# Gated delta rule block: a group's decay product placed after the first merge's copy, its inverse cut into pieces over chunks 2 to 6, and the transposing copy placed after the merge's copies

## The edit

Two lines change. INV_AT moves the pieces: before, slots 1 to 5 hold 1, 2, 3, 3 and 2 of them; now slots 2 to 6 hold 2, 2, 3, 3 and 1. And in SLOT the step `ntd` moves from behind the products to behind `y4`, and `xt` moves from ahead of `x4` to behind it.

```diff
-INV_AT = {1: {"vc": 0}, 2: {"va": 1, "vc": 2}, 3: {"va": 3, "vb": 4, "vc": 5}, 4: {"va": 6, "vb": 7, "vc": 8}, 5: {"va": 9, "vc": 10}}
+INV_AT = {2: {"va": 0, "vc": 1}, 3: {"va": 2, "vc": 3}, 4: {"va": 4, "vb": 5, "vc": 6}, 5: {"va": 7, "vb": 8, "vc": 9}, 6: {"va": 10}}
...
-        "J.nt", "A.ntd", "A.v0", "A.t1", "C.su", "F.hb", "A.tr0", "J.y4", "A.dm", "J.z", "F.c", "A.va", "A.xt", "J.x4", "A.ln", "A.ab",
+        "J.nt", "A.v0", "A.t1", "C.su", "F.hb", "A.tr0", "J.y4", "A.ntd", "A.dm", "J.z", "F.c", "A.va", "J.x4", "A.xt", "A.ln", "A.ab",
```

## What the kernel has to compute

```python
M = jnp.where(slow, jnp.einsum('bhnik,bhnjk->bhnij', k_beta, k) * decay, 0.0)
Ainv = jax.scipy.linalg.solve_triangular(eye + M, jnp.broadcast_to(eye, M.shape), lower=True)
v_t = Ainv @ v_beta
k_cum = Ainv @ (k_beta * jnp.exp(g)[..., None])
...
def step(state, x):
    v_new = v_i - kc_i @ state
    out_i = q_i * jnp.exp(g_i)[..., None] @ state + attn @ v_new
    state = state * jnp.exp(g_last)[..., None, None] + jnp.einsum('bhck,bhcv->bhkv', k_dec, v_new)
```

## Where the time went without the edit

| | |
|---|---|
| median of 3 runs | 1323.66 us (1321.49 to 1323.85) |
| the profiled execution | 1318.38 us, its span 1316.6 us |
| granted clock of TensorE over the span | 0.982 |
| PE busy | 1186.9 us (90%) |
| DVE busy | 960.6 us (73%) |
| ACT busy | 921.5 us (70%) |
| POOL busy | 374.5 us (28%) |

### Its profile

One profiled execution on the slowest core, in us unless ns is written; L12 is line 12 of the kernel. 1 busy time (PEld: TensorE's weight loads), 2 busy tenths in 40 slices (PEclk: granted clock), 3 DMA queues, 4 the chain that ended last, 5 costly groups with the idle time before them and its releaser, 6 DMA issues.

```text
span 1316.6 us, 27266 instructions
## 1 busy us (share of the span) xinstructions
PE 1186.9 (90%) x9582; PEld 829.3 (63%) x9646; DVE 960.6 (73%) x2589; ACT 921.5 (70%) x2372; POOL 374.5 (28%) x283
## 2 busy tenths in 40 slices
PE   5765899999999999999999999999999988789899
PEld 4432566666666666666666666666666656567677
DVE  5586689758995789668976799578966896586542
ACT  4666877787777877787788787787788776343321
POOL 0001333323333233333332233323333323332200
PEclk9888999999999999999999999999999998999999
DMA  4023110231004200411023100420040100600000
GB/s 146 24 49 69 33 37 10 61 55 37 10 13 86 57 9 9 86 38 30 9 61 54 37 9 12 87 58 9 5 82 18 33 24 18 154 3 1 9 9 17
DMA packets 131111, 51.58 MB, mean 39 GB/s; under 512 B 103296, under 2 KB 123584, under 8 KB 130976
## 3 DMA queue, kind: packets, MB, share of 16 engines
q1 hardware_dynamic: 130976, 49.83, 16.8%
HBM read 35.99 MB, written 13.83 MB: 38 GB/s over the span
## 4 chain that ended last, share of the span: by engine, by line
PE 59%; DVE 17%; ACT 11%; issue 9%; DMA 1%; POOL 0%; DVEq 0%; ACTq 0%; POOLq 0%
PE l L514 8%; PE p L665 7%; PE gb_ps L588 7%; DVE acc L1060 4%; PE o_ps L642 4%; PE o_ps L643 3%; PE p L633 3%; PE p L650 3%; PE kq_ps L582 3%; PE tr L525 3%; DVE prod L1111 3%; DVE xu L1115 3%; PE p L623 2%; PE l L463 2%; PE l L612 2%
## 5 line engine op out<-in xcount | busy, mean ns | idle before, releaser
L920 POOL TENSOR_TENSOR rho<-msq,half 128x4 f32<-128x4 f32 x64 | 65.3, 1021 | 760.6 <-DVE msq L1159 760.6
L1060 DVE SCALAR_TENSOR_TENSOR acc<-raw,cw,acc 128x1024 f32<-128x1024 f32 x192 | 253.0, 1319 | 6.1 <-ACT acc L765 3.8
L514 PE MATMUL l<-hT,wp 128*128 128x512 f32 x472 | 225.4, 600 | 15.1 <-ACT acc L765 9.0
L514 PEld LDWEIGHTS l<-hT,wp 128*128 128x128 f32 x472 | 85.7, 193 | 80.8 <-issue 72.9
L665 PE MATMUL p<-wo,ogT 128*128 128x256 f32 x512 | 128.9, 395 | 0.0
L588 PE MATMUL gb_ps<-wz,hT 128*128 128x512 f32 x256 | 127.0, 618 | 0.0
L909 POOL TENSOR_TENSOR xt<-xtc,cst 128x512 f32<-128x512 f32 x64 | 117.4, 1834 | 0.0
L916 POOL TENSOR_TENSOR qe<-kq,qe 128x512 f32<-128x512 f32 x64 | 103.3, 1614 | 21.1 <-ACT qe L821 21.1
L909 POOL TENSOR_TENSOR xm<-xc,cst 128x512 f32<-128x512 f32 x64 | 81.4, 1273 | 94.1 <-DMA xc<-x_scratch 87.4
L783 ACT ACTIVATE v<-tr,kabs 128x128 f32<-128x128 f32 x240 | 68.6, 369 | 56.0 <-PE tr L525 56.0
L1111 DVE TENSOR_TENSOR prod<-blk,xu 128x126 f32<-128x126 f32 (+35 forms) x488 | 100.2, 247 | 9.8 <-DMA blk<-nt_scratch 4.6
(11 more groups left out here) (234 smaller groups left out, 2582.5 us busy)
## 6 DMA issues: line engine op xcount, KB each, us to landing
wp<-wqkvT SPq DMA_DIRECT2D x64, 128.0 KB, 2.2
wz<-wzT SPq DMA_DIRECT2D x8, 512.0 KB, 4.7
nt_scratch<-xtu SPq DMA_DIRECT2D x8, 512.0 KB, 5.1
blk<-nt_scratch SPq DMA_DIRECT2D x8, 512.0 KB, 3.3
wo<-woutT SPq DMA_DIRECT2D x8, 512.0 KB, 3.5
x_scratch<-xu SPq DMA_DIRECT2D x8, 384.0 KB, 4.8
xt_scratch<-xtu SPq DMA_DIRECT2D x8, 384.0 KB, 5.4
xc<-x_scratch SPq DMA_DIRECT2D x8, 384.0 KB, 4.6
```

The costliest lines, as they stand in the source:

```text
L514: m = pe.matmul(proj_bank(a, hf)[:, :], wp[:, kt, t, :], hT[:, kt, hf * 512:hf * 512 + 512], start=(kt == 0), stop=(kt == KT - 1))
L1060: dve.scalar_tensor_tensor(out=acc[:, a % 2, :], in0=raw[:, a % 2, k:k + S], scalar=cw[:, col, k:k + 1], in1=acc[:, a % 2, :], op0=ALU.mul ...
```

## Expected

TensorE, 90% busy, bounds it, its gaps being waits mostly for DVE. Six rounds at -3.0 us give -18.1, the last round -0.1, group 1 0: -18.2, so 1323.66 becomes 1305.5 us; range 1299 to 1315.

## On the chip

Faster: a run takes 1.7% less time than it did.

| | before | after |
|---|---|---|
| median | 1323.66 us (1321.29 to 1324.73, 5 runs) | 1300.68 us (1298.61 to 1303.75, 5 runs) |
| profiled execution | 1318.38 us, span 1316.6 | 1298.61 us, span 1296.8 |

The ratio is 0.9834, with a 95% interval from 0.9815 to 0.9853. The change takes 23.0 us off the median and 19.8 us off the profiled span; 18.2 had been forecast, which made a median of 1305.5, and the range reached from 1299 to 1315.

What follows compares the result with a forecast made beforehand.

Steps and rivals of the forecast that it cites:

- the 1.22 us: Slot 1: moving DVE's decay product `ntd` behind `w4` returns its whole length, as TensorE waits 1.9 us there: -1.22 us.
- its wait gets looser: Slots 1 to 2: `xtu`'s store starts some 3 us later, but piece 0 reads it back about 11 us later.
- the forecast of 16.9: Slot 4: with pieces 4, 5, 6 it becomes like old slot 3, 16.9 us: -1.0.
- The inherited 0.8 for `r`: Slot 6: takes over old slot 5's 1.1 us wait for `r`, less 0.32 for a lighter `vc`: +0.76.
- the fit of pieces 7 and 10 under DVE's wait for L665: Slots 5 and 6, at `va`: 2.40 and 1.84 us fit DVE's 2.56 us wait for TensorE and cost nothing.
- the end of the wait for ACT: Slot 6: with `xt` behind `x4`, the wait of `y5` for ACT's copies goes: -0.8 us.
- The 0.4 for `w4` in slot 6: Slot 6: wait from an `acc` lengthened beside GpSimd's `expand`, expected to shrink: -0.2, between 0 and -0.4.
- The first rival: Slots 4 to 6: waits move and do not go, except the `y5` wait; 1312 us, chance 0.18.
- The chain behind piece 10: Slots 6 to 7: copy, store, load, `expand`, `wz` come 1.8 us later, within 5.5 us of slack at `z`: cost 0.
- The second and third rival: Slot 7, `z` waits for late `wz`: slow transfers lose 10 us, 1316, chance 0.08; or slower than before, 1334, chance 0.04.
- The piece at `vb` of slot 53: Last round, slot 53: DVE sets the pace, so the third piece, 2.20 us, is fully paid: +2.0 to +2.2.
- the wait for w2: Last round, slot 55: DVE's 3.10 us wait grows as the copy of slot 54 ends later: +0.8.

Runs made afterwards that it cites:

- the copy's move alone: The kernel before with only the transposing copy `xt` moved behind the merge's three copies `x4`; 1318.39 us, ratio 0.9983.
- the table alone: The kernel before with only the INV_AT line changed, both steps left in place; 1330.16 us, ratio 1.0067.
- the best table: The changed kernel with finer cuts for groups 2 to 8, 13 pieces, three each in slots 2 to 5; 1283.18 us, ratio 0.9714.

## Looking back

### Why the prediction was right, and where it wasn't

**The bound, and slot 1.** The six full rounds go by the waits that the earlier trace rows named. Slot 1 gave 1.14 of the 1.22 us; the wait fell from 1.94 to 0.8. I wrote that nothing else stood between, and for this kernel that is so.

**What made it possible.** The prediction said of the load that feeds piece 0 that its wait gets looser. So it did: column 0 starts 15.5 us behind the store's issue (597.23 against 581.77), where 8.4 are needed, some 10 us later in the round than before and not 11. It did not price what happens if piece 0 stays. The experiments do: the move costs 30 us alone and gives about 7 with piece 0 one slot on (1316.56 for 1323.43). The table is what pays for the move.

**Slot 3, the step that failed.** "Slot 3 is full even with the three it has now, so these stay at 16.9": it took 17.28, and slot 4 17.1 instead of 16.9. I had reasoned that less work on DVE can't make a slot longer. It can. With two pieces, DVE reaches `r` early and waits for TensorE, while `msq` has already released GpSimd; `expand`'s second product then starts 0.16 us ahead of `acc`. Before, in the same slot, `acc` started 0.13 us ahead and it was `expand` that took 2.29 us, where nobody waited for it. In slot 4 it is the same: `acc` takes 2.01 us, and the forecast of 16.9 misses by 0.2. The run with the shortened `expand` gives the 0.4 and 0.2 back.

The Trainium skill, page "SBUF — State Buffer", section "Who interferes with whom", says that the order of issue decides which of the two blocks, and this trace agrees: 2.19 against 1.28 us for `acc` when it is second. The prediction weighed the rule only for slot 7, where there is room. There it was right to count 0, and the meeting did come:

```profile
676.33 1.93 DVE L1060 SCALAR_TENSOR_TENSOR acc<-raw,cw,acc 128x1024 f32<-128x1024 f32 x1
```

Before the change this `acc` took 1.27 us. The 0.66 us more fall where DVE is idle for 6.3 us, and slot 7 gets no longer.

**Slots 4 to 6.** -0.77, -0.52 and -0.40 for forecast -1.0, -0.4 and -0.3. The inherited 0.8 for `r`, the fit of pieces 7 and 10 under DVE's wait for L665 and the end of the wait for ACT are all in the rows. The 0.4 for `w4` in slot 6 is gone whole, where half had been counted; that `acc` is back at 1.28 us. The first rival, that waits only move, falls, as slots 4 to 6 are 1.7 us shorter in sum.

**The chain behind piece 10.** 2.1 us later for 1.8, `expand` waits 1.49 us, `z` waits for nothing, slot 7 is unchanged. The second and third rival fall.

**The last round.** The sum came out, about +0.1 for slots 49 to 56 against -0.1, but by luck, as its parts were wrong both ways. Waits of TensorE in slots 53 and 54 after the change, and below them before:

```profile
PE p L633 <- DVE r L1136: 4.9, 2, 2.7
PE l L617 <- DVE w L1129: 1.9, 1, 1.9
```

```profile
PE p L633 <- DVE r L1136: 6.0, 2, 3.3
PE l L612 <- ACT xt L840: 1.3, 1, 1.3
```

The piece at `vb` of slot 53 is paid with 1.9 us, forecast as 2.1. But the two slots together take 35.0 us for 37.0 before, as the clock was at 0.91 in both before and fell in one of them only after the change (0.90 in slot 54). That is 1.6 us of TensorE's busy time. In slots 55 and 56 the wait for w2 grew more than I said. VectorE and TensorE after the change, and with w2 loaded early:

```profile
1111.41 1.62 DVE L1251 TENSOR_REDUCE small<-raw 128x1 f32<-128x1408 f32 x1 [5.64 <-DMA raw<-w2T]
...
1115.49 0.87 PE L658 MATMUL tr<-cst,og 128*128 128x128 f32 x3 [6.29 <-DVE og L1166]
```

```profile
1106.84 1.62 DVE L1251 TENSOR_REDUCE small<-raw 128x1 f32<-128x1408 f32 x1
...
1110.92 0.63 PE L658 MATMUL tr<-cst,og 128*128 128x128 f32 x4 [0.67 <-DVE og L1166]
```

VectorE waits 5.64 us for 3.10, and slot 56 is 3.7 us longer, which I had as 0.8. Of the 3.7, 2.6 are wait (TensorE's L658 waits 6.29 us for 3.74) and 1.1 are the work behind it at a lower clock: from L658 to L665 of that slot it is 7.5 us for 6.4, and 5.0 with w2 early, at full clock. The term was sized by when the copy ends and left out that the rest gets there earlier: counted from TensorE's L633 of slot 53, w2 is there 1.5 us later and VectorE is ready for it 1.0 us earlier.

**Why 23 and not 18.** Six rounds at 2.5 us are 15.0, and the span lost 19.8. The difference in the profiled pair: 1.4 at the program's start, ahead of everything the change touches; 1.0 in the slot before slot 0, 1.6 in slot 33 and 1.75 in slot 48, all with more of TensorE's time at the lower clock in the kernel before; 1.6 the other way in slot 61; what is left, some 0.6, is mostly slot 2, which was up to 0.5 us longer in some rounds before. The one at slot 33 most likely belongs to the change. Over rounds 2 to 7, the profiled executions of the kernel before, of the copy's move alone and of the table alone, all with 1.9 us of wait in slot 1, show slot 1 at about 20.8 us and not 19.2 in 8 of 18 cases. The profiles in which that wait is 0.8 or less show it in none of 60. But 5 of the 8 are from the copy's move alone, whose profiled execution is the slowest of its twelve; without it there are 3 of 12. As an estimate, 7 rounds times 1.6 us times 3/12 to 8/18 is 3 to 5 us more for the median. Where each of the other falls of the clock comes from was not tested; those of slots 48 and 61 come and go from run to run. The prediction has no term for any of this. Its mechanism gives the 15.0 us of the rounds, where it had 18.1, and these alone would have made a median of about 1308.7. The other 8 of the 23.0 us are the clock and the scatter, so how near the total lies to the forecast is in part luck.

### What to carry to other kernels

Before a step moves later, follow what it feeds to the last reader, and move that reader too: 1.1 us won in slot 1 cost 6 in slot 2 where a store, a load and one queued instruction stood behind. Fill an underused engine evenly instead of emptying it ahead of a shared resource; the best table was the one in which VectorE is neither late for TensorE nor so early that GpSimd gets in first. And read the clock beside a wait: removing half a wait may be worth more than its length, here by the estimate above.

### What was not expected of the hardware

A single wait of TensorE of 1.9 us in a slot otherwise busy was followed by a stretch at the lower clock in some rounds (0.92 in the mean over the slot, +1.6 us) and not in others of the same execution; one of 4.0 us by a longer one in the round shown (0.85, TensorE's busy time 2.3 us longer); one of 0.8 us or less in slot 1 in none of 60 cases. Two engines that differ by 0.2 to 0.3 us in who starts first exchange about 1 us of duration: `acc` 2.19 and `expand` 1.27, or `acc` 1.28 and `expand` 2.29.
